# Where ScalarE copies and squares the next chunk's x in a recommendation tower

## The chip, the cores and the metric

The kernel runs on one core of a Trainium2 chip. The metric is the device time of one execution in microseconds (us), as a median over runs. The engines of a core work side by side: TensorE (PE) multiplies matrices into PSUM, VectorE (DVE) multiplies and subtracts tiles, ScalarE (ACT) rounds, copies and applies functions, GpSimd (POOL) gathers and subtracts, SyncE (SP) issues most transfers. They wait for each other by semaphores.

## The reference, cut to what matters

For 1024 samples, 32 embedding rows of 16 values each are fetched from 32 tables by index. They go through a compressed interaction network of three layers: each layer multiplies the 32 fields with the maps of the layer before, and contracts the products with a weight. Sums over the 16 embedding positions feed a dense top of three matrices.

```python
e = jnp.stack([tbl_f[ids[:, f]] for f in range(32)], axis=1)      # 1024 x 32 x 16
for i in range(3):                                                # h = x0 at first
    z = (x0[:, :, None, :] * h[:, None, :, :]).reshape(B, F * G, E)
    y = relu(einsum('oc,bce->boe', W[i], z) + b[i])               # 128 maps
    x_keep, h = (y[:, :64], y[:, 64:]) if i != 2 else (y, y)
    xs.append(x_keep)
z = concatenate(xs, axis=1).sum(axis=2)
h = relu(concatenate([z, dense_ctx], axis=1) @ W_top1 + b_top1)
y = relu(h @ W_top2 + b_top2) @ W_top3
```

## The kernel before

The batch runs in 32 chunks of 32 samples; a chunk has 512 columns (32 samples by 16 positions). Its x is gathered by POOL into `gathered`, written by SP to `x_scratch` in HBM in three copies, and read back in two forms: `xall` (all 32 fields, four times over the partitions) and `xsh` (16 tiles of shifted fields, in four blocks, loaded one after the other). Both have two buffers, taken in turn by the chunks. `feed` holds SP's transfers of one chunk; it starts when DVE has made the second product of layer 2 two chunks before, since that frees the first block of `xsh`.

A layer's products are 16 tiles, made in 8 pairs. DVE makes a pair in one instruction (`make`, line 700: a pair of `xsh` times h, where h1 and h2 lie in PSUM). A pair is of one of three kinds. Kind W stays in full precision (`whole`) and PE multiplies it as it is. Kinds P and D are split into a rounded high part and a low part, so that PE can use its faster format in three terms: ACT rounds them (`take_high`, line 525, into `phigh` or `dhigh`). The low part of a P pair is POOL's (`take_low`, line 407, `plow`), that of a D pair is DVE's own (`take_low`, line 709, `dlow`). A D pair is made into one PSUM buffer (`dfull`, a part of `banks`), so the next D pair waits until DVE has taken the low part. Layer 1 has the kinds P D W P P W D W for its pairs 0 to 7, layer 2 has D P P D W P W D.

Layer 0 is different. For two pairs DVE multiplies `xsh` by a copy of x in PSUM (`xps`, line 716), which ACT's `copy_x` puts there from `xall` (line 506). The squares of x are made by ACT's `square` (three instructions, lines 514 to 516, into `sqfull` and `sqhigh`), their low part is POOL's `take_square_low` (line 414, into `zsq`), and PE uses it as the last matmul of layer 0 (line 853).

The order on each engine is written by hand, chunk by chunk, as the functions `chunk` of each engine give it; the first and the last four chunks are unrolled, the 24 between run in a loop with four chunks in its body. In the turn of chunk c, DVE makes layer 1 of c, the last three pairs of layer 2 of chunk c - 1 (5, 6 and 7, the "tail"), layer 0 of c + 1, and pairs 0 to 4 of layer 2 of c. PE follows with layer 1 of c (pairs in the order 2, 1, 0, 5, 7, 3, 6, 4), the tail of c - 1, layer 0 of c + 1 and layer 2 of c. ACT's `pass_on1` makes h2 of the chunk by two relus (line 499) once PE is through with layer 1, and DVE's first product of layer 2 waits for it. `pass_on0` does the same for h1 of the next chunk behind layer 0. POOL has the gathers in between: half of chunk c + 2's eight and half of chunk c + 3's.

In the last chunk there is no next x; ACT and DVE prepare the top there instead. SP loads the weights of the top behind the feeds of chunks 0 and 1.

Of the kernel before, what the change touches and what calls it, by code (L numbers as in the profile page):

```python
# [100 lines left out]
def starts_at_zero(c):  # L101
    return isinstance(c, int) and c == 0


def is_last(c):
    return isinstance(c, int) and c == CHUNKS - 1
# [38 lines left out]
def dlrm_tower(nc, tables, ids, field_base, dense_t, w0a, w0b, w0sq,  # L145
# [10 lines left out]
    with ctx:  # L156
# [227 lines left out]
        @block.gpsimd  # L384
        def _(pool):
            def stage_rows(c, s):

                nc.gpsimd.tensor_copy(rows_now[s][:, :], rows_sb[:, bass.ds(c * PER_GROUP, PER_GROUP)]
                                      ).then_inc(rows_staged, 1)

            def rows_there():
                pool.wait_ge(rows_staged, 1)
                pool.sem_inc(rows_staged, -1)

            def gather(s, n):
                pool.indirect_dma_start(  # L396
                    out=gathered[s][:, n * EMBED:(n + 1) * EMBED], out_offset=None,
                    in_=tables,
                    in_offset=bass.IndirectOffsetOnAxis(ap=rows_now[s][:, n:n + 1], axis=0),
                ).then_inc(gather_done[s], 16)  # L400

            def take_low(layer, c, s, g):
                n, k = number(layer, c, g), slot(layer, c, s, g)

                pool.wait_ge(high["P"], n + 1)
                wait(pool, used["P"], n - PRING + 1)
                nc.gpsimd.tensor_tensor(plow[k][:, :, :], pfull[:, k, :, :], phigh[k][:, :, :],  # L407
                                        ALU.subtract).then_inc(low["P"], 1)

            def take_square_low(c):  # L410
                pool.wait_ge(sq_high, c + 1)

                wait(pool, y0_ready, c)
                nc.gpsimd.tensor_tensor(zsq[:, :], sqfull[:, :], sqhigh[:, :],
                                        ALU.subtract).then_inc(sq_low, 1)

            half = PER_GROUP // 2

            def free_buffer(s, turn):

                pool.wait_ge(scratch_written[s], 16 * GROUPS * (turn + 1))

            def chunk(c, s, turn, next_turn):

                two_ahead = not (isinstance(c, int) and c + 2 >= CHUNKS)
                three_ahead = not (isinstance(c, int) and c + 3 >= CHUNKS)
                a, b = s % 2, 1 - s % 2

                def gather_two(first, count):
                    for n in range(first, first + count if two_ahead else first):  # L430
                        gather(a, n)

                def gather_three(first, count):
                    for n in range(first, first + count if three_ahead else first):
                        gather(b, n)

                gather_two(half, 3)
                take_low(1, c, s, 0)
                gather_two(half + 3, 1)
                take_low(1, c, s, 3)  # L440
                if not is_last(c):
                    take_square_low(c + 1)
                take_low(1, c, s, 4)
                if three_ahead:
                    free_buffer(b, next_turn)
                    stage_rows(c + 3, b)
                if not starts_at_zero(c):
                    take_low(2, c - 1, s - 1, 5)
                if three_ahead:
                    rows_there()  # L450
                gather_three(0, 3)
                take_low(2, c, s, 1)
                gather_three(3, 1)
                take_low(2, c, s, 2)

            pool.wait_ge(rows_ready, 1)
            for s in range(2):
                stage_rows(s, s)
                rows_there()
                for n in range(PER_GROUP):  # L460
                    gather(s, n)
            take_square_low(0)
            free_buffer(0, 0)
            stage_rows(2, 0)
            rows_there()
            for n in range(half):
                gather(0, n)
            for c in range(UNROLL):
                chunk(c, c, c // 2, (c + 1) // 2)
            with pool.Fori(1, CHUNKS // UNROLL - 1) as i:  # L470
                for s in range(UNROLL):
                    chunk(UNROLL * i + s, s, UNROLL // 2 * i + s // 2, UNROLL // 2 * i + (s + 1) // 2)
            for c in range(CHUNKS - UNROLL, CHUNKS):
                chunk(c, c % UNROLL, c // 2, (c + 1) // 2)
            take_low(2, CHUNKS - 1, CHUNKS - 1, 5)

        @block.scalar
        def _(act):
# [29 lines left out]
            def square(c, s, turn):  # L508
                act.wait_ge(xall_loaded[s], 16 * GROUPS * (turn + 1))

                wait(act, sq_low, c)
                if starts_at_zero(c):
                    act.wait_ge(zeroed, 2)
                nc.scalar.activation(sqfull[SQ_ROUND, :].bitcast(fp32r), xall[s][SQ_ROUND, :], ACT.Square)
                nc.scalar.activation(sqfull[SQ_HL, :], xall[s][SQ_HL, :], ACT.Square)  # L515
                nc.scalar.activation(sqhigh[SQ_HL, :], xall[s][SQ_HL, :], ACT.Square
                                     ).then_inc(sq_high, 1)

            def take_high(layer, c, s, g):
                kind, n, k = KIND[layer][g], number(layer, c, g), slot(layer, c, s, g)  # L520
                full = pfull[:, k, :, :] if kind == "P" else dfull
                act.wait_ge(made[kind], n + 1)

                wait(act, used[kind], n - RING[kind] + 1)
                nc.scalar.copy((phigh if kind == "P" else dhigh)[k][:, :, :], full  # L525
                               ).then_inc(high[kind], 1)
# [15 lines left out]
            def pass_on1(c):  # L542
                out_ready(act, 1, c)
                if not starts_at_zero(c):

                    g = last_made(2)
                    act.wait_ge(made[KIND[2][g]], number(2, c - 1, g) + 1)
                relu(h2[0:HALF, :], y1[0:HALF, :], bias[1][0:HALF, :])
                relu(h2[HALF:MAPS, :], y1[0:HALF, :], bias[1][0:HALF, :]).then_inc(h2_ready, 1)
# [12 lines left out]
            def round_top(name):  # L562
                for x, high_part, _, _ in TOP_SPLITS[name]:
                    rounding = nc.scalar.copy(high_part, x)
                rounding.then_inc(top_high, 1)
# [11 lines left out]
            def chunk(c, s, next_turn):  # L577
                first, last = starts_at_zero(c), is_last(c)
                a, b = s % 2, 1 - s % 2
                if last:  # L580
                    act.wait_ge(top_loaded, TOP_LOADS * 16)

                    g = MADE[2][-1]
                    act.wait_ge(made[KIND[2][g]], number(2, c - 1, g) + 1)
                    round_top("dense")
                else:
                    square(c + 1, b, next_turn)
                take_high(1, c, s, 0)
                take_high(1, c, s, 1)
                if not last:  # L590
                    copy_x(c + 1, b, next_turn)
                take_high(1, c, s, 3)
                take_high(1, c, s, 4)
                take_high(1, c, s, 6)
                if not first:
                    take_high(2, c - 1, s - 1, 5)
                    take_high(2, c - 1, s - 1, 7)
                if last:

                    g = last_made(2)  # L600
                    act.wait_ge(made[KIND[2][g]], number(2, c - 1, g) + 1)
                    round_top("wt1d")
                    round_top("wt1")
                    act.wait_ge(pooled01, CHUNKS // 2)
                    act.wait_ge(pooled2, CHUNKS // 2)
                    round_top("pool of half 0")
                pass_on1(c)
                take_high(2, c, s, 0)
                take_high(2, c, s, 1)
                take_high(2, c, s, 2)  # L610
                if not first:
                    after_layer2(c - 1, b)
                take_high(2, c, s, 3)
                if last:
                    round_top("wt2")
                else:
                    pass_on0(c + 1)
                    keep0(c + 1, b)
                keep1(c, a)
# [363 lines left out]
```

## Time and profile before

| what | us |
|---|---|
| median of 3 runs (988.8 to 990.63) | 989.35 |
| the profiled execution's own time | 986.05 |
| its span, first to last instruction | 984.1 |
| PE busy (share of the span) | 927.7 (94%) |
| DVE busy | 895.0 (91%) |
| POOL busy | 747.0 (76%) |
| ACT busy | 606.4 (62%) |

How to read it: the rows further down come from one profiled execution, whose own time is that of the second line. Times of rows count from the first instruction. In a timeline a row has its start, its duration, engine, line and operation, what it writes and reads, how many instructions it merges, and in brackets the idle time of its engine ahead of it and who ended that. An engine's instructions may overlap by a little, so the pitch from start to start says more than the duration. The shares are averages over the start, 29 chunks in a steady cycle and the top; what one edit is worth is read at its place in the cycle.

### The profile page before, as it was taken

Reading aid. Unit: us, or ns where it says so; the run is one execution under the profiler, and the core shown is the slowest. Engines: PE = TensorE matmul, PEld = TensorE weight load, DVE = VectorE, ACT = ScalarE, POOL = GpSimd, SP = SyncE. Lnnn points to the kernel's source line nnn. Section 1 sums busy time; section 2 is a strip of 40 time slices with the busy share of each in tenths; the row PEclk is TensorE's granted clock in tenths of the full one; section 3 lists DMA queues with packets and bytes.
Section 4 is the critical chain, followed back from the end, with each engine's and each line's share of the span. In section 5 each row is a group of like instructions: output and inputs, shape, how many; then the busy total and the mean of one; then the engine's idle time right before and its main releaser. Section 6 shows DMA issues by size and latency. Waiting matters only on the chain.

```text
span 984.1 us, 13074 instructions
## 1 busy us (share of the span) xinstructions
PE 927.7 (94%) x3152; PEld 590.7 (60%) x3152; DVE 895.0 (91%) x827; ACT 606.4 (62%) x740; POOL 747.0 (76%) x516
## 2 busy tenths in 40 slices
PE   0379999999999999999999999999999999999999
PEld 0146666666666666666666666666666666666665
DVE  2259999999999999999999999999999999999992
ACT  1145666666666666666666666666666666666654
POOL 6458888888888888888898888888988888865520
PEclk9979999999999999999999999999999999999999
DMA  4897778777887788777877787778777877787000
GB/s 146 191 224 170 164 159 188 168 160 169 177 176 160 164 174 181 162 162 165 183 162 161 167 189 162 161 163 182 167 161 160 187 171 163 154 185 173 10 0 1
DMA packets 56291, 155.50 MB, mean 158 GB/s; under 512 B 17546, under 2 KB 34666, under 8 KB 39883
## 3 DMA queue, kind: packets, MB, share of 16 engines
q1 hardware_dynamic: 46536, 150.43, 68.5%
q0 software_dynamic: 8192, 2.11, 1.9%
q10 hardware_dynamic: 1539, 2.67, 0.8%
q8 instruction: 10, 0.16, 0.1%
q14 instruction: 14, 0.11, 0.0%
HBM read 148.85 MB, written 6.30 MB: 158 GB/s over the span
## 4 chain that ended last, share of the span: by engine, by line
DVE 44%; issue 26%; ACT 17%; PE 5%; DMA 3%; DVEq 2%; POOL 1%; ACTq 1%; SPq 0%
DVE dlow L709 12%; DVE banks L700 12%; DVE whole L700 8%; DVE whole L716 7%; DVE pfull L700 5%; ACT banks L499 4%; ACT kept L499 3%; ACT dhigh L525 3%; ACT phigh L525 3%; PE banks L837 3%; ACT sqfull L515 2%; DMA x_scratch<-gathered 1%; PE banks L861 1%; PE banks L915 1%; DMA gathered<-in_tables,rows_now 1%
## 5 line engine op out<-in xcount | busy, mean ns | idle before, releaser
L407 POOL TENSOR_TENSOR plow<-pfull,phigh 128x1024 fp32r<-128x1024 f32 x192 | 458.9, 2391 | 138.9 <-ACT phigh L525 136.9
L837 PE MATMUL banks<-whole,w_whole 128*128 128x512 f32 x640 | 298.5, 597 | 5.0 <-DVE whole L700 5.0
L396 POOL DMA_INDIRECT gathered<-in_tables,rows_now x256 | 246.6, 963 | 62.9 <-issue 52.0
L525 ACT CAST dhigh<-banks 128x1024 fp32r<-128x1024 f32 x160 | 162.4, 1015 | 211.0 <-DVE banks L700 210.3
L525 ACT CAST phigh<-pfull 128x1024 fp32r<-128x1024 f32 x192 | 201.3, 1048 | 76.1 <-DVE pfull L700 69.3
L700 DVE TENSOR_TENSOR pfull<-xsh,banks 128x1024 f32<-128x1024 f32 x192 | 230.0, 1212 | 6.7 <-ACT banks L499 6.5
L709 DVE TENSOR_TENSOR dlow<-banks,dhigh 128x1024 fp32r<-128x1024 f32 x160 | 194.8, 1218 | 27.4 <-ACT dhigh L525 27.4
L700 DVE TENSOR_TENSOR banks<-xsh,banks 128x1024 f32<-128x1024 f32 x160 | 195.6, 1223 | 9.9 <-ACT banks L499 6.8
L700 DVE TENSOR_TENSOR whole<-xsh,banks 128x1024 f32<-128x1024 f32 x160 | 193.7, 1211 | 0.0
L837 PEld LDWEIGHTS banks<-whole,w_whole 128*128 128x128 f32 x640 | 118.8, 189 | 112.4 <-issue 83.4
L837 PE MATMUL banks<-phigh,w_high 128*128 128x512 f32 x384 | 177.3, 462 | 0.0
L837 PE MATMUL banks<-dhigh,w_high 128*128 128x512 f32 x320 | 143.8, 449 | 16.4 <-DVE dlow L709 15.8
L837 PE MATMUL banks<-plow,w_high 128*128 128x512 f32 x384 | 150.9, 393 | 0.0
L837 PE MATMUL banks<-phigh,w_low 128*128 128x512 f32 x384 | 150.8, 393 | 0.0
L847 PE MATMUL banks<-whole,w 128*128 128x512 f32 x256 | 117.2, 601 | 31.5 <-DVE whole L716 31.5
L837 PE MATMUL banks<-dlow,w_high 128*128 128x512 f32 x320 | 126.5, 395 | 0.0
L837 PE MATMUL banks<-dhigh,w_low 128*128 128x512 f32 x320 | 126.4, 395 | 0.0
L499 ACT ACTIVATE banks<-banks,bias_sb 64x512 f32<-64x512 f32 x128 | 83.3, 651 | 40.0 <-PE banks L837 27.2
L837 PEld LDWEIGHTS banks<-dhigh,w_high 128*128 128x128 f32 x320 | 60.6, 189 | 68.7 <-DVE dlow L709 43.9
L847 PEld LDWEIGHTS banks<-whole,w 128*128 128x128 f32 x256 | 49.1, 192 | 81.3 <-issue 78.8
L837 PEld LDWEIGHTS banks<-phigh,w_high 128*128 128x128 f32 x384 | 72.6, 189 | 29.2 <-issue 15.3
L837 PEld LDWEIGHTS banks<-plow,w_high 128*128 128x128 f32 x384 | 72.7, 189 | 28.9 <-issue 15.3
(61 smaller groups left out, 636.4 us busy)
## 6 DMA issues: line engine op xcount, KB each, us to landing
xsh<-x_scratch SPq DMA_DIRECT2D x512, 256.0 KB, 4.8
xall<-x_scratch SPq DMA_DIRECT2D x128, 64.0 KB, 1.9
x_scratch<-gathered SPq DMA_DIRECT2D x128, 48.0 KB, 2.1
gathered<-in_tables,rows_now POOLq DMA_INDIRECT x256
wt_sb<-in_wt SPq DMA_DIRECT2D x2, 512.0 KB
pfull<-in_w_split ACTq DMA_DIRECT2D x1, 768.0 KB, 5.8
pfull<-in_w_split ACTq DMA_DIRECT2D x1, 640.0 KB, 4.2
w_whole<-in_w_whole ACTq DMA_DIRECT2D x1, 384.0 KB, 6.3
```

Of the source, the lines that this page charges most:

```text
L396: pool.indirect_dma_start(out=gathered[s][:, n * EMBED:(n + 1) * EMBED], out_offset=None, in_=tables, in_offset=bass.IndirectOffsetOnAxis( ...
L407: nc.gpsimd.tensor_tensor(plow[k][:, :, :], pfull[:, k, :, :], phigh[k][:, :, :], ALU.subtract).then_inc(low["P"], 1)
L499: return nc.scalar.activation(dst, src, ACT.Relu, bias=b)
L515: nc.scalar.activation(sqfull[SQ_HL, :], xall[s][SQ_HL, :], ACT.Square)
L525: nc.scalar.copy((phigh if kind == "P" else dhigh)[k][:, :, :], full).then_inc(high[kind], 1)
L700: nc.vector.tensor_tensor(dst, xsh[s % 2][:, g * PAIR:(g + 1) * PAIR, :], twice(h1 if layer == 1 else h2), ALU.mult).then_inc(made[kind], 1)
L709: nc.vector.tensor_tensor(dlow[k][:, :, :], dfull, dhigh[k][:, :, :], ALU.subtract).then_inc(low["D"], 1)
L716: nc.vector.tensor_tensor(whole[slot(0, c, s, g)][:, :, :], xsh[s % 2][:, g * PAIR:(g + 1) * PAIR, :], twice(xps), ALU.mult).then_inc(made ...
L837: last = nc.tensor.matmul(y, w, z, start=start and m == 0, stop=stop and m == len(terms) - 1)
L847: last = nc.tensor.matmul(y0, w0[:, g * PAIR + t, :], whole[slot(0, c, s, g)][:, t, :], start=g == 0 and t == 0, stop=False)
L861: nc.tensor.matmul(bank, w[:, t, maps], x[n][:, t, :], start=t == 0 and w is wt1_high and x is pool_high, stop=False)
L915: last = nc.tensor.matmul(bank, w[:, k, maps], x[n][k], start=k == 0 and j == 0, stop=k == BLOCKS1 - 1 and j == PARTS - 1)
```

## The change

On ACT, `copy_x` of the next chunk moves from behind the second rounding of layer 1 to behind the fourth. `square` of the next chunk moves from the head of the chunk, ahead of all its roundings, to the place right ahead of `pass_on1`, behind the rounding of pair 7 of layer 2. On POOL, `take_square_low` moves from behind pair 3 of layer 1 to behind pair 5 of layer 2, ahead of the gathers for three chunks ahead. No instruction is added or removed, and chunk 31 is as before.

```diff
@@ gpsimd, chunk @@
                 take_low(1, c, s, 3)
-                if not is_last(c):
-                    take_square_low(c + 1)
                 take_low(1, c, s, 4)
                 if three_ahead:
                     free_buffer(b, next_turn)
                     stage_rows(c + 3, b)
                 if not starts_at_zero(c):
                     take_low(2, c - 1, s - 1, 5)
+                if not is_last(c):
+                    take_square_low(c + 1)
                 if three_ahead:
                     rows_there()
                 gather_three(0, 3)
@@ scalar, chunk @@
                     round_top("dense")
-                else:
-                    square(c + 1, b, next_turn)
                 take_high(1, c, s, 0)
                 take_high(1, c, s, 1)
+                take_high(1, c, s, 3)
+                take_high(1, c, s, 4)
                 if not last:
                     copy_x(c + 1, b, next_turn)
-                take_high(1, c, s, 3)
-                take_high(1, c, s, 4)
                 take_high(1, c, s, 6)
                 if not first:
                     take_high(2, c - 1, s - 1, 5)
@@ scalar, chunk @@
                     round_top("pool of half 0")
+                else:
+                    square(c + 1, b, next_turn)
                 pass_on1(c)
                 take_high(2, c, s, 0)
```

## Rows read from the trace of the kernel before

**Rows 1.** Waits of VectorE: waiter, releaser, us in total, times, longest us.

```profile
DVE dlow L709 <- ACT dhigh L525: 27.4, 33, 9.1
DVE whole L716 <- DMA xsh<-x_scratch: 14.5, 1, 14.5
```

**Rows 2.** Timeline of VectorE, chunk 16: start us, us, engine, line, operation.

```profile
497.88 1.21 DVE L700 TENSOR_TENSOR pfull<-xsh,banks 128x1024 f32<-128x1024 f32 x1
...
502.96 1.23 DVE L709 TENSOR_TENSOR dlow<-banks,dhigh 128x1024 fp32r<-128x1024 f32 x1 [0.48 <-ACT dhigh L525]
...
512.02 1.22 DVE L700 TENSOR_TENSOR banks<-xsh,banks 128x1024 f32<-128x1024 f32 x1
...
516.73 1.23 DVE L700 TENSOR_TENSOR banks<-xsh,banks 128x1024 f32<-128x1024 f32 x1
```

**Rows 3.** Timeline of ScalarE, chunk 16.

```profile
498.94 0.63 ACT L514 ACTIVATE sqfull<-xall 64x512 fp32r<-64x512 f32 x1
...
500.75 1.05 ACT L525 CAST phigh<-pfull 128x1024 fp32r<-128x1024 f32 x1
501.82 1.01 ACT L525 CAST dhigh<-banks 128x1024 fp32r<-128x1024 f32 x1
502.86 0.59 ACT L506 COPY banks<-xall 128x512 f32<-128x512 f32 x1
...
507.69 1.01 ACT L525 CAST dhigh<-banks 128x1024 fp32r<-128x1024 f32 x1 [1.21 <-DVE banks L700]
...
513.27 1.02 ACT L525 CAST dhigh<-banks 128x1024 fp32r<-128x1024 f32 x1 [2.36 <-DVE banks L700]
514.89 1.31 ACT L499 ACTIVATE banks<-banks,bias_sb 64x512 f32<-64x512 f32 x2 [0.60 <-PE banks L837]
```

**Rows 4.** Timeline of TensorE, chunk 0 and then chunk 16.

```profile
42.58 3.65 PE L837 MATMUL banks<-whole,w_whole 128*128 128x512 f32 x4 [5.01 <-DVE whole L700]
53.90 0.79 PE L837 MATMUL banks<-dhigh,w_high 128*128 128x512 f32 x1 [7.68 <-DVE dlow L709]
...
504.24 0.50 PE L837 MATMUL banks<-dhigh,w_high 128*128 128x512 f32 x1 [0.18 <-DVE dlow L709]
```

**Rows 5.** Timeline of ScalarE, chunks 0 and 1.

```profile
48.83 0.63 ACT L514 ACTIVATE sqfull<-xall 64x512 fp32r<-64x512 f32 x1 [9.20 <-DMA xall<-x_scratch]
...
67.23 1.31 ACT L499 ACTIVATE banks<-banks,bias_sb 64x512 f32<-64x512 f32 x2 [8.94 <-PE banks L837]
...
79.60 0.63 ACT L514 ACTIVATE sqfull<-xall 64x512 fp32r<-64x512 f32 x1 [1.34 <-DMA xall<-x_scratch]
```

**Rows 6.** Timeline of VectorE, chunks 0 and 1.

```profile
52.62 1.23 DVE L709 TENSOR_TENSOR dlow<-banks,dhigh 128x1024 fp32r<-128x1024 f32 x1 [9.06 <-ACT dhigh L525]
...
68.57 1.23 DVE L700 TENSOR_TENSOR banks<-xsh,banks 128x1024 f32<-128x1024 f32 x1 [6.77 <-ACT banks L499]
...
76.88 1.22 DVE L700 TENSOR_TENSOR pfull<-xsh,banks 128x1024 f32<-128x1024 f32 x1
...
97.30 1.23 DVE L700 TENSOR_TENSOR banks<-xsh,banks 128x1024 f32<-128x1024 f32 x1
```

**Rows 7.** Timeline of VectorE, chunk 31.

```profile
917.23 1.21 DVE L700 TENSOR_TENSOR pfull<-xsh,banks 128x1024 f32<-128x1024 f32 x1
...
928.53 1.22 DVE L709 TENSOR_TENSOR dlow<-banks,dhigh 128x1024 fp32r<-128x1024 f32 x1
...
930.80 1.22 DVE L700 TENSOR_TENSOR banks<-xsh,banks 128x1024 f32<-128x1024 f32 x1
```

**Rows 8.** Timeline of GpSimd, chunk 16.

```profile
514.09 0.99 POOL L396 DMA_INDIRECT gathered<-in_tables,rows_now  x1 [0.16 <-issue]
...
520.24 2.37 POOL L407 TENSOR_TENSOR plow<-pfull,phigh 128x1024 fp32r<-128x1024 f32 x1 [2.67 <-ACT phigh L525]
```

**Rows 9.** Timeline of SyncE's transfer issues, around chunk 0.

```profile
65.35 1.10 SPq L373 DMA_DIRECT2D wt_sb<-in_wt  x1
...
70.95 1.76 SPq L345 DMA_DIRECT2D x_scratch<-gathered  x4
```

## The prediction for the changed kernel

> **What bounds the kernel now.** I read four views in this order: the table of waits, the timeline of VectorE (DVE) over one chunk in the middle, that of ScalarE (ACT) over the same chunk, then all engines over the first 100 us. DVE runs almost back to back: in the waits, only one kind of wait of it recurs, the subtraction for `dlow` waiting for ACT's `dhigh`, 33 times, 27.4 us in all [rows 1]. In chunk 16 that is pair 1 of layer 1: it starts at 502.96 after 0.48 us idle [rows 2]. ACT is late there because it makes the next chunk's squares first: they start at 498.94 and only at 500.75 comes the rounding of pair 0, then that of pair 1, at 501.82 [rows 3]. TensorE (PE) is close behind DVE: it waited 0.18 us for this same `dlow` (504.24) [rows 4]. A single larger block stands at the start. In chunk 0 ACT waits 9.20 us for x of chunk 1 before it can square it (48.83) [rows 5], so DVE waits 9.06 us for `dhigh` (52.62) [rows 6] and PE 7.68 us (53.90) [rows 4]. So there are two sums: one wait at the start, and a cycle of some 29 chunks.
>
> I name points by DVE's instructions: M10 is layer 1's first product, M27 the product of layer 2's pair 7, M20 layer 2's first product, which needs h2.
>
> **The cycle, a chunk in the middle.** Removed: the squares ahead of the two roundings. The `dhigh` that DVE waits for then ends over 1 us before DVE needs it, and the wait of 0.48 us goes. The copy of x moves behind the fourth rounding. There ACT was idle 1.21 us ahead of the next one (507.69) [rows 3], and the copy takes 0.59 (502.86): nothing, with that idle time as its cover; without it, it would cost up to 0.59 per chunk.
>
> Added: the squares now stand between the rounding of M27 and the relu for h2. Queued behind them on ACT is that relu, and who waits for it is DVE's M20 and all behind it. ACT was idle only 0.60 us there (514.89) [rows 3], and the squares take 500.75 - 498.94 = 1.81. From M10 I add:
> - M10 to M27 without any wait: chunk 31 has none, 930.80 - 917.23 = 13.57 [rows 7].
> - M27's start to its rounding: 513.27 - 512.02 = 1.25 [rows 2, 3].
> - A rounding out of `banks` to the next ACT instruction: 502.86 - 501.82 = 1.04 [rows 3].
> - The squares: 1.81. The relu starts at 17.67. PE doesn't set it any more: its end of layer 1 let the relu start at 514.89 - 497.88 = 17.01 before, and PE's own wait for `dlow` goes.
> - The relu pair to M20 where DVE stood waiting: 68.57 - 67.23 = 1.34 [rows 5, 6]. That is 19.01.
> - In the rolled loop a waiting DVE answers later: `dhigh` ends at 502.83, DVE starts at 502.96, 0.13 [rows 2, 3], where in chunk 0 it took 0.03. I take the nearest row, the loop's, so 0.10 more: 19.11.
>
> Before, M10 to M20 is 516.73 - 497.88 = 18.85 [rows 2]. So the chunk gets longer by 0.26: the 0.48 won is spent, as h2 is late next. What comes after M20 hangs on M20 and keeps its distance. I count chunks 2 to 30, 29 of them, alike: 29 x 0.26 = **7.5 us lost**. Bounds: with 0.03 at every hand-off 29 x 0.16 = 4.6. With the rounding answering M27 0.08 later and the relu 0.10 later, which is the same loop's slower answer at two more places, 0.44 per chunk, 12.8 us. Nothing below: three squares and a rounding can't fit into 0.60 us.
>
> The Trainium skill ("ScalarE: Activation LUTs", What ACT_TABLE_LOAD costs) says that back-to-back ACTIVATEs overlap by about 93 ns. Here the rounding at 501.82 lasts 1.01 and the copy starts 0.03 after its end, so this row shows no overlap at a change of function. By the row the cycle loses the 7.5 us above; by the rule each joint of the new row would be shorter, and it would lose about nothing; the mechanism is a rival below.
>
> GpSimd (POOL): the low part of the squares moves from behind pair 3 to behind pair 5 of layer 2. It must now wait for the squares, with three gathers and the next `plow` queued behind. The gathers began 514.09 - 497.88 = 16.2 behind M10 [rows 2, 8]. Now the squares are done at 17.67, and their low part, with half the elements of a `plow` of 2.37, takes an estimated 1.2: the gathers begin near 18.9 to 19.0, 2.8 later. The `plow` behind them waited 2.67 us for ACT (520.24) [rows 8], and h2 gives it another 0.26: 2.93, a cover that just holds, so nothing. Where it doesn't, that `plow` slips by the tenths that lack. The gathers are three of eight for a chunk three ahead, and the last of the eight don't move. SP's queue is not touched, though it waits for M20's neighbour and so shifts with the chunk.
>
> **The start.** In chunk 0 ACT no longer meets x of chunk 1 ahead of its first four roundings. DVE can subtract at 52.62 - 9.06 = 43.56 [rows 6]. PE is then busy with its first pair until 42.58 + 3.65 = 46.2 [rows 4] and goes straight on. Its way from pair 1 to the relu for h2 took 67.23 - 53.90 = 13.33 in chunk 0 [rows 4, 5], after a long idle time, and 514.89 - 504.24 = 10.65 in chunk 16 [rows 3, 4]. So the relu comes at 56.9 to 59.5 rather than 67.23. The x copy waits until 48.83 as before, and only pair 6's rounding stands behind it, which PE uses last but one. Tiles of x (`xsh`) bound DVE once in the whole run [rows 1], and chunk 0's later blocks were issued well ahead.
>
> M20 of chunk 0 comes 1.34 later and M10 of chunk 1 another 76.88 - 68.57 = 8.31 [rows 6]: 66.5 to 69.2. The subtraction of pair 6 is due 928.53 - 917.23 = 11.30 later [rows 7]: 77.8 to 80.5. Now x of chunk 2 can be late: it landed at 79.60 [rows 5]. It is written after M20's neighbour in chunk 0 (SP at 70.95), but SP was busy with the loads for the top until 65.35 + 1.10 = 66.45 [rows 9], so it gains at most 4.5 us: 75.1 to 79.6. Copy and rounding behind it take 0.59 + 1.01 and two gaps, 1.65, so pair 6 is subtracted at 77.8 to 81.3. I take the middle, 79.6. From there to M20 of chunk 1 is 19.01 - 11.30 = 7.71: 87.3, where it was 97.30 [rows 6]. **10.0 us won**, with bounds of 8.3 and 11.8.
>
> **How the numbers follow.** 7.5 - 10.0 = -2.5 us. The profiled execution takes 986.05 (span 984.1), 3.3 below the median of the runs, 989.35. I take the difference over: median 986.8, profiled execution about 983.5. Less than 0.2%, 2.0 us, can't be told from no change here. Two large terms nearly cancel, so the sign is less sure than either. The bounds give 989.35 - 11.8 + 4.6 = 982.1 and 989.35 - 8.3 + 12.8 = 993.8.
>
> **Rivals.**
> - *The chain through h2 costs more (0.12).* Same place, the relu behind the squares in the rolled loop, at 0.44 per chunk: 12.8 - 10.0 = +2.8, 992.1. It outweighs the start from 10.0 / 29 = 0.34 per chunk on. For it: the loop's hand-off above answers after 0.13. Against it: ACT stands idle ahead of M27's rounding, which then starts 0.03 after M27, and the relu's conditions are long met.
> - *The start gives little (0.08).* Loading holds back chunk 1 or 2, and the 10 us shrink to 3: 989.35 + 7.5 - 3 = 993.8. For it: x of the next chunk was waited for in chunk 0 and in chunk 1 (1.34 us at 79.60) [rows 5]. Against: even with x at 79.60 the way to M20 gives 8.3.
> - *ACT's instructions overlap (0.10).* Three squares of 0.63 take 1.81, so somewhere among them is an overlap of 0.08 [rows 3]. With as much at the other three joints of the new row, from the rounding to the relu, and without the gap of 0.03 ahead of the squares, M20 comes 0.27 earlier, at 18.84, as before. The cycle then costs nothing: 979.4. Against it: the copy at 502.86 shows no overlap behind a rounding. If the squares were hidden altogether, DVE's 0.48 x 29 would come on top: 965.
> - The forecast holds 0.70: about 0.46 of that faster by over 0.2%, 0.22 within, 0.02 slower.
>
> Faster: 0.46 + 0.10 = 0.56. Within: 0.22 plus 0.03 from the first two rivals' edges, 0.25. Slower: 0.19. The range runs from 982.0, the lower bound, to 991.0: the third rival is left out below and most of the first two above, some 0.2 in all.
>
> **What the profile after would show.** `dlow` waiting for `dhigh` must be gone from DVE's waits but for a few in the last chunk, and DVE's product into `banks` must wait for ACT's relu some 29 times, 0.6 to 0.9 us each. M10 to M20 must be near 19.1. ACT's relu for h2 must follow the squares with no idle time. POOL must idle over 2 us ahead of the squares' low part. DVE's first `dlow` must start near 43.5, M20 of chunk 1 near 87. Wrong would be: a wait of PE at layer 0 (squares too late for it), DVE waiting for `xsh` in chunks 1 to 3, M10 to M20 at 18.8 or below, or above 19.3.

## The result, and the profile after

The changed kernel takes 980.92 us as a median of 4 runs (979.56 to 981.51), the kernel before 989.48 beside it: a ratio of 0.991, with an interval of 0.9893 to 0.9928. The change wins 8.6 us; the forecast was 2.5, in a range that ended at 982.0. The sign was right, the size was not. The profiled execution of the changed kernel takes 981.39 us, with a span of 979.4.

I read the same views as before, in the same order. First the waits of VectorE, as in [rows 1]:

```profile
DVE banks L700 <- ACT banks L499: 22.0, 30, 1.5
DVE whole L716 <- DMA xsh<-x_scratch: 18.0, 2, 15.2
DVE dlow L709 <- ACT dhigh L525: 8.5, 4, 5.2
```

The wait of `dlow` has nearly gone: four times are left, all in chunks 0 and 1 and at the end. In its place stands the wait of a product into `banks` for ACT's relu, 30 times. Chunk 16 shows both; here VectorE, which answers to [rows 2]:

```profile
492.62 1.21 DVE L700 TENSOR_TENSOR pfull<-xsh,banks 128x1024 f32<-128x1024 f32 x1
...
497.14 1.22 DVE L709 TENSOR_TENSOR dlow<-banks,dhigh 128x1024 fp32r<-128x1024 f32 x1
...
506.19 1.22 DVE L700 TENSOR_TENSOR banks<-xsh,banks 128x1024 f32<-128x1024 f32 x1
...
511.50 1.23 DVE L700 TENSOR_TENSOR banks<-xsh,banks 128x1024 f32<-128x1024 f32 x1 [0.71 <-ACT banks L499]
```

And ScalarE in the same chunk, which answers to [rows 3]:

```profile
500.67 0.59 ACT L506 COPY banks<-xall 128x512 f32<-128x512 f32 x1
501.86 1.02 ACT L525 CAST dhigh<-banks 128x1024 fp32r<-128x1024 f32 x1 [0.60 <-DVE banks L700]
...
507.44 1.01 ACT L525 CAST dhigh<-banks 128x1024 fp32r<-128x1024 f32 x1 [2.36 <-DVE banks L700]
508.36 0.63 ACT L514 ACTIVATE sqfull<-xall 64x512 fp32r<-64x512 f32 x1
508.99 0.62 ACT L515 ACTIVATE sqfull<-xall 32x512 f32<-32x512 f32 x1
509.53 0.61 ACT L516 ACTIVATE sqhigh<-xall 32x512 fp32r<-32x512 f32 x1
510.16 1.31 ACT L499 ACTIVATE banks<-banks,bias_sb 64x512 f32<-64x512 f32 x2
```

From layer 1's first product to layer 2's it is 511.50 - 492.62 = 18.88, where it was 18.85. So one wait was swapped for another of almost the same price, and the cycle stands still: from the first product of chunk 2 to that of chunk 31, 811.15 us before and 812.06 after.

The gain lies ahead of chunk 2. VectorE in chunks 0 and 1, to be held against [rows 6]:

```profile
44.61 1.22 DVE L709 TENSOR_TENSOR dlow<-banks,dhigh 128x1024 fp32r<-128x1024 f32 x1
...
59.31 1.23 DVE L700 TENSOR_TENSOR banks<-xsh,banks 128x1024 f32<-128x1024 f32 x1 [1.46 <-ACT banks L499]
...
67.60 1.22 DVE L700 TENSOR_TENSOR pfull<-xsh,banks 128x1024 f32<-128x1024 f32 x1
...
84.20 1.23 DVE L709 TENSOR_TENSOR dlow<-banks,dhigh 128x1024 fp32r<-128x1024 f32 x1 [5.19 <-ACT dhigh L525]
...
91.81 1.23 DVE L700 TENSOR_TENSOR banks<-xsh,banks 128x1024 f32<-128x1024 f32 x1
```

Chunk 1 begins 9.3 us earlier than before (67.60 for 76.88). Then 5.19 us are lost again at `dlow` of pair 6, so that layer 2 of chunk 1 starts 5.5 us earlier (91.81 for 97.30). One wait is new and was not forecast: at 55.49, in the turn of chunk 0, VectorE waits 2.82 us for the tiles of chunk 1 (the second wait for `xsh` in the table above). It costs nothing, as the product behind it waits for h2 all the same (1.46 us at 59.31). ScalarE tells why the 5.19 us are lost, as in [rows 5]:

```profile
49.89 0.59 ACT L506 COPY banks<-xall 128x512 f32<-128x512 f32 x1 [1.86 <-DMA xall<-x_scratch]
...
57.96 1.31 ACT L499 ACTIVATE banks<-banks,bias_sb 64x512 f32<-64x512 f32 x2 [4.86 <-PE banks L837]
...
82.63 0.59 ACT L506 COPY banks<-xall 128x512 f32<-128x512 f32 x1 [7.07 <-DMA xall<-x_scratch]
```

x of chunk 2 comes at 82.63, later than in the kernel before (79.60), although chunk 1 is ahead. SyncE's issues, to be held against [rows 9]:

```profile
59.62 6.76 SPq L373 DMA_DIRECT2D bt_sb<-in_bt  x1
66.42 1.14 SPq L373 DMA_DIRECT2D wt_sb<-in_wt  x1
67.69 4.64 SPq L345 DMA_DIRECT2D x_scratch<-gathered  x4
79.43 1.73 SPq L353 DMA_DIRECT2D xall<-x_scratch  x4
```

The write of chunk 2's x begins right behind the loads of the top, and SyncE waits for its landing until 79.43. Over this time the transfer engines run dry (columns of the stretches: width, busy time and count of PE, PEld, DVE, ACT and POOL, PE's granted clock, the transfer engines' busy share, GB/s):

```profile
72.00:74.00 2.00, 2.00 (x8) 1.30 (x7) 2.00 (x3) 1.05 (x1) 1.98 (x2) 1.00 0.95 198
74.00:76.00 2.00, 2.00 (x8) 1.32 (x7) 2.00 (x3) 1.05 (x1) 1.82 (x3) 1.00 0.21 56
76.00:78.00 2.00, 2.00 (x9) 1.49 (x8) 2.00 (x3) 0.00 (x0) 2.00 (x1) 1.00 0.23 58
78.00:80.00 2.00, 2.00 (x6) 0.80 (x6) 1.00 (x1) 0.00 (x0) 2.00 (x2) 1.00 0.03 9
```

Last, GpSimd in chunk 16, which answers to [rows 8]:

```profile
510.29 1.29 POOL L414 TENSOR_TENSOR zsq<-sqfull,sqhigh 128x512 fp32r<-128x512 f32 x1 [2.71 <-POOLq L393]
511.73 0.99 POOL L396 DMA_INDIRECT gathered<-in_tables,rows_now  x1
...
515.24 2.38 POOL L407 TENSOR_TENSOR plow<-pfull,phigh 128x1024 fp32r<-128x1024 f32 x1
```

GpSimd now idles 2.71 us ahead of the squares' low part, and the `plow` behind the gathers follows them with no idle time: the tie that was forecast. It starts 515.24 - 511.50 = 3.74 us behind layer 2's first product, 0.23 later than before (520.24 - 516.73 = 3.51), and nothing behind it moves for that: from this product to the next chunk's first one it is 9.12 us, and it was 9.11.

After reading the two traces my theory was this: the cycle is won and lost by equal parts, all of the gain is at the start, and it is less than it could be because x of chunk 2 is held up by the loads of the top. Rivals: part of the gain is in the cycle; the cycle is held by something else than h2; or x of chunk 2 is late for the sake of chunk 1's own tiles. The ratios of the experiments stand against runs of the kernel before on the same chip, whose medians are 989.0 to 989.6 us. Differences from the changed kernel are between medians on different chips, so they hold to some tenths of a microsecond.

### The profile page after: what moved, and what is told of

Its sections match the earlier page's. It is cut to its first block and busy times, and to the rows that moved or that the text cites. A ratio compares the mean times of both kernels' runs of the same rounds, so it can differ in the third digit from the quotient of the medians.

```text
span 979.4 us, 13074 instructions
## 1 busy us (share of the span) xinstructions
PE 926.4 (95%) x3152; PEld 589.4 (60%) x3152; DVE 892.6 (91%) x827; ACT 605.0 (62%) x740; POOL 749.4 (77%) x516
## 5 line engine op out<-in xcount | busy, mean ns | idle before, releaser
L396 POOL DMA_INDIRECT gathered<-in_tables,rows_now x256 | 246.6, 963 | 64.7 <-issue 56.9
L700 DVE TENSOR_TENSOR whole<-xsh,banks 128x1024 f32<-128x1024 f32 x160 | 193.6, 1210 | 0.0
L414 POOL TENSOR_TENSOR zsq<-sqfull,sqhigh 128x512 fp32r<-128x512 f32 x32 | 41.2, 1288 | 79.9 <-POOLq L393 74.5
L716 DVE TENSOR_TENSOR whole<-xsh,banks 128x1024 f32<-128x1024 f32 x64 | 75.0, 1211 | 18.5 <-DMA xsh<-x_scratch 18.0
```

Source lines behind the costliest of these rows:

```text
L396: pool.indirect_dma_start(out=gathered[s][:, n * EMBED:(n + 1) * EMBED], out_offset=None, in_=tables, in_offset=bass.IndirectOffsetOnAxis( ...
L700: nc.vector.tensor_tensor(dst, xsh[s % 2][:, g * PAIR:(g + 1) * PAIR, :], twice(h1 if layer == 1 else h2), ALU.mult).then_inc(made[kind], 1)
L716: nc.vector.tensor_tensor(whole[slot(0, c, s, g)][:, :, :], xsh[s % 2][:, g * PAIR:(g + 1) * PAIR, :], twice(xps), ALU.mult).then_inc(made ...
```

## The experiments

**The kernel before, again (`e1`).** No edit. The two medians lie 8.6 us apart, the two profiled executions only 4.7.

> The kernel before, unchanged, for a second profile. Its first profiled execution took 986.05 us where its other runs have a median of 989.48; the change's profiled execution took 981.39 where its runs have 980.92. If the 3.4 us are a chance of the start (when gathers and loads meet), this profile shows them ahead of chunk 2: layer 2's first product of chunk 1 later than 97.30 by some 3 us, and the cycle from layer 1's first product of chunk 2 to that of chunk 31 again 811.15 us. Rival: the cycle itself varies between executions, and the 811.15 is then nearer 814.

Measured: a median of 989.2, ratio 0.9994 (0.9985 to 1.0002). Its profiled execution took 988.74 us, 2.7 more than the first one. VectorE in chunk 1:

```profile
85.01 1.23 DVE L709 TENSOR_TENSOR dlow<-banks,dhigh 128x1024 fp32r<-128x1024 f32 x1 [3.45 <-ACT dhigh L525]
99.83 1.23 DVE L700 TENSOR_TENSOR banks<-xsh,banks 128x1024 f32<-128x1024 f32 x1 [1.15 <-ACT banks L499]
```

Layer 2 of chunk 1 starts at 99.83 rather than 97.30. Of these 2.5 us, 1.5 are there because x of chunk 2 comes that much later (81.09). The rest comes through TensorE: it waits 2.19 us for this `dlow` rather than 0.76, and its granted clock is then 0.50 (the level of 1.2 GHz) in most of the time from 87 to 91, where it stayed at 1.00 (2.4 GHz) in the first profile; ScalarE's relu for h2 then waits 2.14 us for TensorE, 0.58 in the first profile, and VectorE 1.15 us for h2. From chunk 2 to chunk 31 it is 811.39, as before but for 0.24. So the start varies between executions, not the cycle, and the profile on which the prediction rests was by chance a fast one. Against this second profile the change wins 108.59 - 100.58 = 8.0 us up to the first product of chunk 2, and loses 0.7 in the cycle: 7.4 us in the span, near the 8.6 of the medians. The other 1.2 us are how far these two executions lie from their medians (0.7 and 0.5).

**Only the cycle (`e2`), only the start (`e3`).**

```diff
+def moved(c):
+    return not (isinstance(c, int) and c < 2)      # e2
+    return isinstance(c, int) and c < 2            # e3
...
                     round_top("dense")
+                elif not moved(c):
+                    square(c + 1, b, next_turn)
                 take_high(1, c, s, 0)
...
-                else:
+                elif moved(c):
                     square(c + 1, b, next_turn)
                 pass_on1(c)
```

The copy of x and the low part of the squares go by the same condition.

> Chunks 0 and 1 in the order of before, chunks 2 to 30 in the order of the change. If the cycle costs next to nothing and all of the gain is at the start (my reading of the two traces: 0.03 us per chunk, about 1 us in all), this takes as long as the kernel before, 0 to +1 us. By my prediction's sum for the cycle it would be 7.5 us slower. If a part of the 8.6 us between the medians were won in the cycle, it would be 3 to 4 us faster.

> Chunks 0 and 1 in the order of the change, chunks 2 to 30 in that of before. If the whole gain is at the start, this is as fast as the changed kernel or 1 us faster, 980 to 981 us. By my prediction's sums it would win 10 us without the 7.5 lost, 979. If a part were won in the cycle, it would take 984 or more.

Measured: `e2` 990.17, ratio 1.0009 (1.0 to 1.0019). Its cycle takes 812.27 from chunk 2 to 31, 28.01 per chunk. So in the cycle the change wins nothing; it costs about 1 us, not 7.5. (Its profiled execution is slower than its median, 992.01 us, by its start: chunk 2 begins at 110.84.)

`e3` takes 986.15, ratio 0.9969 (0.9956 to 0.9981): only 3.1 to 3.5 us of the 8.6, where I had expected all. VectorE in chunk 2 of `e3`, the first one in the old order (VectorE's code stands ten lines lower, so L719 is the subtraction and L710 the product; ScalarE's stands six lower, L531 the rounding and L505 the relu):

```profile
109.31 1.23 DVE L719 TENSOR_TENSOR dlow<-banks,dhigh 128x1024 fp32r<-128x1024 f32 x1 [5.55 <-ACT dhigh L531]
125.08 1.23 DVE L710 TENSOR_TENSOR banks<-xsh,banks 128x1024 f32<-128x1024 f32 x1 [2.10 <-ACT banks L505]
```

Chunk 2 begins at 99.15, ahead even of the changed kernel's 100.58. But then x of chunk 3 isn't there yet, and the old order needs it at the head of the chunk: chunk 2 takes 35.05 us. VectorE waits 5.55 us for the rounding and then 2.10 us for h2: TensorE had stood idle from 104.8 to 110.6, its granted clock was 0.50 from there to 116, and the relu for h2 waited 3.10 us for it (123.74). In the changed kernel chunk 2 takes 28.01, as the copy asks for x only some 8 us into the chunk and the squares nearly 16. So the lead of the start has to be carried through chunk 2, and of the two orders only the new one does that. The parts at the start and in the cycle don't add up: each alone wins 3 us or nothing, together they win 8.6.

**The squares one step earlier (`e4`).** Between the roundings of pairs 5 and 7 of layer 2, ScalarE idles for 2.36 us.

```diff
                     take_high(2, c - 1, s - 1, 5)
+                if not last:
+                    square(c + 1, b, next_turn)
+                if not first:
                     take_high(2, c - 1, s - 1, 7)
...
-                else:
-                    square(c + 1, b, next_turn)
                 pass_on1(c)
```

> As the change, but the squares stand one step earlier, between the roundings of pairs 5 and 7 of layer 2, where ScalarE is idle 2.36 us in the changed kernel's trace and the squares take 1.81. If h2 behind the squares is what holds the cycle (VectorE waits 0.71 us for it in each chunk), this wait goes as well, and the cycle falls from 28.0 to what TensorE needs, about 27.5: 13 to 15 us faster than the changed kernel, 966 to 968. Rival: the squares delay the rounding of pair 7, or TensorE's own work is already the bound at 28.0, and nothing is won.

Measured: 964.55, ratio 0.9748 (0.9735 to 0.9761), 16.4 us faster than the changed kernel. The cycle is 27.40 to 27.45. ScalarE there (an added line moves the line numbers behind it by one, here and in `e9` and `e10`):

```profile
495.11 1.05 ACT L525 CAST phigh<-pfull 128x1024 fp32r<-128x1024 f32 x1 [1.17 <-DVE pfull L701]
496.06 0.63 ACT L514 ACTIVATE sqfull<-xall 64x512 fp32r<-64x512 f32 x1
496.70 0.63 ACT L515 ACTIVATE sqfull<-xall 32x512 f32<-32x512 f32 x1
497.23 0.61 ACT L516 ACTIVATE sqhigh<-xall 32x512 fp32r<-32x512 f32 x1
498.51 1.02 ACT L525 CAST dhigh<-banks 128x1024 fp32r<-128x1024 f32 x1 [0.66 <-DVE banks L701]
500.66 1.31 ACT L499 ACTIVATE banks<-banks,bias_sb 64x512 f32<-64x512 f32 x2 [1.13 <-PE banks L838]
```

The squares fit with 0.66 us to spare, and the relu for h2 now waits for TensorE instead of standing behind them. In the middle neither VectorE nor TensorE shows a wait any more. That h2 behind the squares held the changed kernel's cycle is shown: take it away, and each chunk falls by 0.56 to 0.60 us.

**The loads of the top later (`e5`), and with the squares earlier (`e6`).**

```diff
-            for dst, src in top:
-                sp.dma_start(dst, src).then_inc(top_loaded, 16)
             for c in range(2, UNROLL):
                 feed(c, c % 2, c // 2)
+            for dst, src in top:
+                sp.dma_start(dst, src).then_inc(top_loaded, 16)
```

> The changed kernel with SyncE's loads of the top moved behind the feeds of chunks 2 and 3. In the changed kernel's trace x of chunk 2 lands only at 82.6, though its first half-step was issued at 67.7 and the transfer engines were nearly idle from 74 to 80. If the loads of the top (issued from 56 to 67.6, one of them taking 6.8 us to issue) hold x of chunk 2 up, it now lands near 72, ScalarE's copy in chunk 1 waits no more, and layer 2's first product of chunk 1 comes at 86 to 87 rather than 91.81: about 5 us faster than the changed kernel, 975 to 976. Rival: the four megabytes of shifted tiles of chunk 1 set it, whose landing the move leaves alone: nothing won.

> The squares ahead of the rounding of pair 7 (the version that took 964.55) together with the loads of the top behind the feeds of chunks 2 and 3. The two gains lie in different places, the cycle and the start: about 5 us less, 959 to 960, if the loads hold x of chunk 2 up. By the rival, 964.5.

Measured: `e5` 975.66, ratio 0.9861 (0.9843 to 0.9879), about 5.3 faster than the changed kernel; `e6` 958.96, ratio 0.9692 (0.9673 to 0.971), 5.6 faster than `e4`. SyncE in `e5`:

```profile
60.24 1.76 SPq L345 DMA_DIRECT2D x_scratch<-gathered  x4
69.37 1.73 SPq L353 DMA_DIRECT2D xall<-x_scratch  x4
```

ScalarE's copy in chunk 1 then starts at 74.14 with no idle time, and layer 2's first product of chunk 1 at 85.06. The loads of the top held x of chunk 2 up; chunk 1's own tiles are the same in both. What went with them is SyncE's time: the write is issued 7.5 us earlier (60.24 for 67.69), in 1.76 us instead of 4.64, and lands 10.1 us earlier (69.37 for 79.43). From its last issue to its landing it is 7.4 us here and 7.1 in the changed kernel; that part did not shrink. `e6` is the fastest of all: 30 us under the kernel before.

**The copy stays (`e7`), only the copy moves (`e8`).**

```diff
                 take_high(1, c, s, 1)
+                if not last:                       # e7: the change with the copy here
+                    copy_x(c + 1, b, next_turn)
                 take_high(1, c, s, 3)
                 take_high(1, c, s, 4)
-                if not last:                       # e8: the kernel before with the copy here
-                    copy_x(c + 1, b, next_turn)
```

> The change with the copy of x left behind the second rounding; only the squares (and their low part) move. In the middle of the run ScalarE has room at either place: cycle 28.00 as in the change. At the start the copy waits for x of chunk 1 until 49 with two more roundings behind it, so TensorE gets pairs 3 and 4 later: by my reading of the start, chunk 0 and chunk 1 each lose 2 to 5 us of what the change won, 983 to 986. If only the squares' move matters, 981.

> The kernel before with only the copy of x moved behind the fourth rounding; squares and their low part as before. The squares still wait for x at the head of chunks 0 and 1, and the wait of 0.48 us for the rounding of pair 1 stays in the cycle: as the kernel before, 989 to 990. If the copy ahead of two roundings was itself late in the cycle, up to 0.5 us per chunk faster.

Measured: `e7` 982.34, ratio 0.9929 (0.9912 to 0.9946); `e8` 989.4, ratio 1.0001 (0.9987 to 1.0014). ScalarE in chunks 0 and 1 of `e7`:

```profile
48.83 0.59 ACT L506 COPY banks<-xall 128x512 f32<-128x512 f32 x1 [6.71 <-DMA xall<-x_scratch]
...
81.27 0.59 ACT L506 COPY banks<-xall 128x512 f32<-128x512 f32 x1 [10.82 <-DMA xall<-x_scratch]
```

The copy waits longer there, with two more roundings behind it, and the first product of chunk 2 comes at 102.03 rather than 100.58. So the squares' move carries nearly all of the gain; the copy's move adds 1.4 us to it at the start, less than the 2 to 5 that I had expected, and without the squares' move it is worth nothing.

**A fourth square, in the changed kernel (`e9`) and in the kernel before (`e10`).** It stands behind the second of the three and squares 32 rows of x into rows whose values TensorE never uses.

```diff
                 nc.scalar.activation(sqfull[SQ_HL, :], xall[s][SQ_HL, :], ACT.Square)
+                nc.scalar.activation(sqfull[SQ:128, :], xall[s][SQ:128, :], ACT.Square)
                 nc.scalar.activation(sqhigh[SQ_HL, :], xall[s][SQ_HL, :], ACT.Square
```

> The change with a fourth square, of 32 rows that nothing uses, among the three: 0.54 to 0.64 us more between the rounding of pair 7 and the relu for h2. If the chain through h2 carries the cycle, each chunk gets longer by just that, and VectorE's wait for h2 grows from 0.71 to 1.25 to 1.35: 29 chunks, 16 to 19 us slower than the changed kernel, 997 to 999. Rival: something else than h2 (the low part of the squares, TensorE) holds the cycle at 28.00, and it is slower by less than half of that.

> The kernel before with the same fourth square, at the head of the chunk: the rounding that VectorE waits for comes 0.54 to 0.64 us later. What is open is the answer of a waiting VectorE: 0.13 us after ScalarE's end in the loop of the kernel before (wait of 0.48), 0.03 for h2 in the loop of the changed kernel (wait of 0.71). If the answer belongs to the place, it stays 0.13, the wait becomes 1.02 to 1.12 and the cycle 28.51 to 28.61. If it belongs to a short wait, it falls to 0.03 and the wait is 0.92 to 1.02, the cycle 28.41 to 28.51. Either way 13 to 19 us slower than the kernel before, as with the fourth square in the changed kernel.

Measured: `e9` 1003.27, ratio 1.0138 (1.0117 to 1.0159); its cycle is 28.77, 0.77 more per chunk, and VectorE's wait for h2 is 1.47. ScalarE in `e9`:

```profile
518.46 1.02 ACT L526 CAST dhigh<-banks 128x1024 fp32r<-128x1024 f32 x1 [2.36 <-DVE banks L701]
519.37 0.63 ACT L514 ACTIVATE sqfull<-xall 64x512 fp32r<-64x512 f32 x1
520.01 0.63 ACT L515 ACTIVATE sqfull<-xall 32x512 f32<-32x512 f32 x1
520.65 0.63 ACT L516 ACTIVATE sqfull<-xall 32x512 f32<-32x512 f32 x1
521.29 0.63 ACT L517 ACTIVATE sqhigh<-xall 32x512 fp32r<-32x512 f32 x1
521.95 1.31 ACT L499 ACTIVATE banks<-banks,bias_sb 64x512 f32<-64x512 f32 x2
```

The squares now take 521.95 - 519.37 = 2.58, 0.78 more. The fourth costs its 0.64. Another 0.10 is the overlap between the last two squares (509.53 in the changed kernel, where the one before ends at 508.99 + 0.62), which the new one stands between: their step was 0.54 and is 0.64 now. The rest, 0.04, is spread over the other joints. What the squares take more, the cycle takes more, one to one. That was larger than my 0.54 to 0.64, so the time lies above my 997 to 999; the mechanism is the one expected.

`e10` takes 1011.93, ratio 1.0234 (1.0212 to 1.0256), with a cycle of 28.73: 0.76 more per chunk and 22.9 us in all, above my 13 to 19, since the fourth square costs here what it cost in `e9`. ScalarE's rounding and VectorE behind it:

```profile
516.00 1.01 ACT L526 CAST dhigh<-banks 128x1024 fp32r<-128x1024 f32 x1
```

```profile
517.14 1.23 DVE L710 TENSOR_TENSOR dlow<-banks,dhigh 128x1024 fp32r<-128x1024 f32 x1 [1.24 <-ACT dhigh L526]
```

The rounding ends at 517.01 and VectorE starts at 517.14: 0.13 again, though the wait is now 1.24 us rather than 0.48. The slow answer doesn't come from a short wait; it belongs to that place in the loop. Chunk 28 of the kernel before, which is unrolled, shows the same hand-off outside the loop: the rounding ends at 837.53 + 1.01 = 838.54 and VectorE starts at 838.57, after 0.03. Its chunks outside the loop take 27.88 to 27.89, those in it 27.97. Why this subtraction answers later in the loop, and the product behind h2 doesn't, was not tried.

**The low part of the squares stays (`e11`).**

```diff
                 take_low(1, c, s, 3)
+                if not is_last(c):
+                    take_square_low(c + 1)
                 take_low(1, c, s, 4)
...
-                if not is_last(c):
-                    take_square_low(c + 1)
                 if three_ahead:
```

> The change on ScalarE alone: GpSimd takes the squares' low part where it did before, behind pair 3 of layer 1, and so waits there for squares that now come 13 us later, with the low parts of pair 4 and of layer 2's pair 5 queued behind. TensorE needs pair 4 last in layer 1, h2 needs the end of layer 1: some 5 us per chunk, 150 us slower than the changed kernel. Rival: enough of it is hidden that it costs under 1 us per chunk.

Measured: 1184.78 in a single run, 204 us slower than the changed kernel and more than the 150 expected; the chunks take 34.3 to 35.6 us, 6.3 to 7.6 more each. TensorE's granted clock is 0.925 on average, where it is 0.993 in the changed kernel. GpSimd, and VectorE behind it:

```profile
542.14 1.26 POOL L414 TENSOR_TENSOR zsq<-sqfull,sqhigh 128x512 fp32r<-128x512 f32 x1 [7.65 <-ACT sqhigh L516]
543.36 2.34 POOL L407 TENSOR_TENSOR plow<-pfull,phigh 128x1024 fp32r<-128x1024 f32 x1
```

```profile
549.86 1.23 DVE L700 TENSOR_TENSOR banks<-xsh,banks 128x1024 f32<-128x1024 f32 x1 [7.14 <-ACT banks L499]
```

GpSimd waits 7.65 us for the squares with the low part of pair 4 behind, TensorE waits 4.95 us for that, and VectorE waits 7.14 us for h2. The low part has to move along.

## Why the prediction missed, step by step

- **The wait of 0.48 us goes:** it did, in the whole cycle.
- **The copy is free in the cycle:** it is. The idle time ahead of the next rounding fell from 1.21 to 0.60, by about the copy's 0.59, and `e8`, where only the copy moves, has the cycle of the kernel before.
- **The cycle loses 0.26 us per chunk, 7.5 in all:** this is the step that failed, by its size. Measured are 0.03 per chunk and 0.7 to 1.1 us in all (811.15 and 811.39 before, 812.06 and 812.27 after, with `e1` and `e2`). The chain was the right one, as `e4` and `e9` show, and most terms held to 0.01: 13.57 to M27, 1.25 to its rounding, 1.80 for the squares, 1.34 from the relu to M20. Two terms were too large. A rounding to the squares takes 508.36 - 507.44 = 0.92, not the 1.04 that I had taken from a rounding ahead of the copy. And the term of 0.10 for the loop's later answer measured nothing: VectorE answers h2 after 0.03, not 0.13 (510.16 + 1.31 = 511.47 against 511.50). The 0.13 is real, but it belongs to the subtraction, as `e10` shows, and I had carried it over to another instruction. With these, 13.57 + 1.25 + 0.92 + 1.80 + 1.34 = 18.88. The bound that I had reasoned to, 0.16 per chunk, was too high as well, since it kept the 1.04.
- **The rival of overlaps** had the outcome that came nearest (979.4 against 980.92), but only a third of its mechanism: one more joint overlaps, not three. So its number is in part luck; the rest of what it needed came from h2's quick answer. The squares start 0.09 before the rounding's end (507.44 + 1.01); the relu starts 0.02 behind the last square (509.53 + 0.61). The argument against this rival was the copy that shows no overlap behind a rounding, taken for a change of function; but both of these are a `copy` in the kernel, and the real change, from rounding to square, is where the 0.09 appears. Of the overlap of about 93 ns that the Trainium skill states for back-to-back ACTIVATEs ("ScalarE: Activation LUTs", What ACT_TABLE_LOAD costs) this trace shows two instances in the new row, at the rounding and within the squares, and none at the other two joints.
- **The start wins 10.0 us:** this term was too large against the profile that it was worked out from, 5.5 measured. Up to the relu for h2 of chunk 0 it held: 57.96, in the range of 56.9 to 59.5. What failed is the bound for x of chunk 2. I let its landing at most stay at 79.6; it came at 82.63, so pair 6 was subtracted at 84.20, not at 77.8 to 81.3, and from there to layer 2's first product the sum held again (7.61 for 7.71). Its write was issued 3.3 us earlier than before, right behind the loads of the top, but the issue took 4.64 us instead of 1.76, and from the last issue to the landing it was 7.1 us instead of 3.7: it landed 3 us later (79.43 for 76.44). `e5`, without these loads ahead of it, has x of chunk 2 in time; why the landing took 7.1 us stays open. What it means for other executions is the next point.
- **The difference carries over to the median:** this failed too. The first profile was 3.4 us under its own median, the changed kernel's is not. The second profile (`e1`) shows where: x of chunk 2 came 1.5 us later and layer 2 of chunk 1 2.5. Against it the start's term is 8.0.
- **The low part of the squares is hidden:** it is. The tie that was worked out missed by the 0.23 us that the `plow` slips, and nothing came of it. `e11` shows the price without that move.
- **The sum:** -10.0 + 7.5 was forecast, and -8.0 + 0.7 is what the spans of `e1` and the changed kernel show. The forecast is short by 6 us because the loss of the cycle was put some 7 us, seven to ten times, too high. The start, put 2 us too high against `e1`, hides a part of this error, and these two executions lie 1.2 us nearer to each other than the medians do.

## What to carry to other kernels

Where a chain of four hand-offs decides a sign over 29 repetitions, take each joint from a row with the same pair of instructions on both sides, and where there is none give it bounds of a tenth of a microsecond or more both ways: here two joints, 0.22 us per chunk together, were nearly the whole error of the cycle. An order that asks for data later pays at the start of a pipeline, where data are late, but here only where every chunk that was still catching up had the new order. And a wait that moved rather than went names the next edit: the squares one step further cost nothing and won another 16 us.

## What the runs showed of the hardware that was not expected

- ScalarE's instructions overlap at some joints only. 0.09 us from a rounding to a square, 0.08 between two squares on the same 32 rows, none between squares on different rows (0.64 apart for 0.63, in `e9`), none from a rounding to the copy into PSUM (1.04 apart for 1.01). What decides this was not tried.
- VectorE's answer to ScalarE in the loop is 0.13 us at the subtraction and 0.03 at the product behind h2, whether it waited 0.48 or 1.24 us at the one place, and 0.71 or 1.47 at the other. Outside the loop it is 0.03 at the subtraction too (chunk 28).
- A write of 192 KB landed 7.1 us after its last issue in the changed kernel (67.69 + 4.64 to 79.43), while the transfer engines' share was 0.03 to 0.23 from 74 to 80; in `e5`, with no loads of the top ahead of it, 7.4 us, and in the kernel before 3.7 (70.95 + 1.76 to 76.44). What it waits for was not separated.
- x that comes 1.5 us later at the start can cost more than 1.5 us. In `e1` TensorE stood idle for 2.19 us, its granted clock was then 0.50 for most of 4 us, and layer 2 of chunk 1 came 2.5 us later; in the first profile, after 0.76 us idle, the clock stayed at 1.00.
